# A causal attention block on one core: VectorE's four row maxima in a row, and the stacks of rotated rows issued from GpSimd's queue

### What is the reference?

```python
q = einsum('bsd,qd->bsq', x, wq)            # 16 heads of 64
kv_latent = einsum('bsd,ld->bsl', x, w_kv_down)
k = einsum('bsl,ql->bsq', kv_latent, w_k_up)
v = einsum('bsl,ql->bsq', kv_latent, w_v_up)
q = q * cos + _rotate_half(q) * sin
k = k * cos + _rotate_half(k) * sin
scores = einsum('bhsd,bhtd->bhst', q, k) / sqrt(64) + causal
probs = softmax(scores)
out = einsum('bhst,bhtd->bhsd', probs, v)
return einsum('bsq,dq->bsd', out, wo)
```

### What was edited?

Four edits in the order of work, none in what is computed.

1. DVE, iteration k: all four maxima of k+1 come first, then `turn(e)`, then the two transpositions of k, then `reciprocals(k)`. `row_max` gets a wait for the transposition that read its buffer two groups earlier, which stands ahead of it on the same engine.
2. PE, iteration k: `short_scores(k+1)` comes ahead of `rotary(e)`.
3. `stack(n, p)` for n of 1 and more moves from SP's loop to POOL's, behind `rotate(e)`: `stack(n, 0)` at k = 8n-4, `stack(n, 1)` at k = 8n-1. That is 14 stacks, 56 transfers.
4. The stacks of unit 0 stay on SP and get semaphores of their own (`in_first`), and the waits on `in_qk` count one less. SP waits for the last stacks at its end.

```diff
@@ the stacks of unit 0, SP @@
-                                     roped[n % 2][HALF * head:HALF * head + HALF, :, t, :]).then_inc(in_qk[p], 16)
+                                     roped[n % 2][HALF * head:HALF * head + HALF, :, t, :]).then_inc(in_first[p], 16)
@@ SP's loop @@
             for k in range(-1, GRPS):
-                n = unit_of(k + 3)
-                if (k + 3) % 8 == 0 and 1 <= n < UNITS:
-                    sp.wait_ge(rot_done, PIECES * (n + 1))
-                    stack(n, 0)
-                n = unit_of(k + 1)
-                if (k + 1) % 8 == 0 and 1 <= n < UNITS:
-                    sp.wait_ge(short_done, 2 * 8 * n)
-                    stack(n, 1)
                 if k >= 0 and k % 2:
                     exchange(k // 2)
...
@@ PE, long_scores @@
                 if k % 4 == 0:
-                    pe.wait_ge(in_qk[pair_of(k)], STACK * (unit_of(k) + 1))
+                    n, p = unit_of(k), pair_of(k)
+                    if n:
+                        pe.wait_ge(in_qk[p], STACK * n)
+                    else:
+                        pe.wait_ge(in_first[p], STACK)
@@ PE's loop @@
                     turn_slow(k)
+                if k + 1 < GRPS:
+                    short_scores(k + 1)
                 for e in pieces_at(k):
                     if k >= LAG + 1:
                         pe.wait_ge(scaled_done, 4 * (k - LAG - 1) + 2)
                     pe.wait_ge(rope_dve, e)
                     rotary(e)
-                if k + 1 < GRPS:
-                    short_scores(k + 1)
@@ DVE, row_max @@
                 if k >= 2:
                     dve.wait_ge(slow_pe, k - 1)
+                    dve.wait_ge(zig_done, 2 * (k - 2) + r % 2 + 1)
@@ DVE's loop @@
                     row_max(k + 1, 0)
                     row_max(k + 1, 1)
+                if k + 1 < GRPS:
+                    row_max(k + 1, 2)
+                    row_max(k + 1, 3)
+                for e in pieces_at(k):
+                    turn(e)
                 if k >= 0:
                     turn_fast(k, 0)
                     turn_fast(k, 1)
-                if k + 1 < GRPS:
-                    row_max(k + 1, 2)
-                    row_max(k + 1, 3)
-                if k >= 0:
                     reciprocals(k)
-                for e in pieces_at(k):
-                    turn(e)
@@ POOL @@
+            def stack(n, p):
+                for a in range(2):
+                    for t in range(2):
+                        head, at = 2 * p + a, HD * a + HALF * t
+                        pool.dma_start(qk[p][at:at + HALF, :, :],
+                                       roped[n % 2][HALF * head:HALF * head + HALF, :, t, :]).then_inc(in_qk[p], 16)
...
                 for e in pieces_at(k):
                     rotate(e)
+                n = unit_of(k + 4)
+                if (k + 4) % 8 == 0 and 1 <= n < UNITS:
+                    pool.wait_ge(rot_done, PIECES * (n + 1))
+                    stack(n, 0)
+                n = unit_of(k + 1)
+                if (k + 1) % 8 == 0 and 1 <= n < UNITS:
+                    pool.wait_ge(short_done, 2 * 8 * n)
+                    stack(n, 1)
```

More of the change, by code:

```diff
@@ L200, in block_kernel @@
         in_fast = [sem("in_fast0"), sem("in_fast1")]
+        in_first = [sem("in_first0"), sem("in_first1")]
         in_qk = [sem("in_qk0"), sem("in_qk1")]
@@ L264, in _ @@
             sp.dma_start(out_tiles[:, QB:, :], acc[:, QB:, :]).then_inc(stored, 16)
+            for p in range(PAIRS):
+                sp.wait_ge(in_qk[p], STACK * (UNITS - 1))
             sp.wait_ge(stored, 32)
@@ L847, in rotate @@
                     for p in range(PAIRS):
-                        pool.wait_ge(in_qk[p], STACK * (n - 1))
+                        if n == 2:
+                            pool.wait_ge(in_first[p], STACK)
+                        else:
+                            pool.wait_ge(in_qk[p], STACK * (n - 2))
                 x1, x2 = prod[:, e % 2, 0], prod[:, e % 2, 1]
```

### What does the profiler show before the change?

One profiled execution on the slowest core, in us unless ns is written; L12 is line 12 of the kernel. 1 busy time (PEld: TensorE's weight loads), 2 busy tenths in 40 slices (PEclk: granted clock), 3 DMA queues, 4 the chain that ended last, 5 costly groups with the idle time before them and its releaser, 6 DMA issues.

```text
span 584.9 us, 13186 instructions
## 1 busy us (share of the span) xinstructions
PE 521.5 (89%) x4658; PEld 367.0 (63%) x4658; DVE 440.9 (75%) x921; ACT 367.5 (63%) x972; POOL 194.9 (33%) x271
## 2 busy tenths in 40 slices
PE   3899999986699999999999999999999999888865
PEld 2657777653366766666666666666666766565554
DVE  5495546448798988989888989888998988777710
ACT  2364222245477776777777777777777777787742
POOL 2003404001133344444344444344443333222231
PEclk9699999998799999999999999999999999999997
DMA  9400003202577668877876887688768777787671
GB/s 276 124 1 2 0 1 74 71 2 61 120 180 178 166 150 190 197 170 165 197 184 148 188 183 178 156 194 199 195 143 183 184 166 176 181 191 166 149 168 37
DMA packets 41618, 83.26 MB, mean 142 GB/s; under 512 B 13633, under 2 KB 20689, under 8 KB 41425
## 3 DMA queue, kind: packets, MB, share of 16 engines
q1 hardware_dynamic: 38992, 80.97, 59.1%
q10 hardware_dynamic: 2560, 1.45, 0.8%
HBM read 5.84 MB, written 1.05 MB: 12 GB/s over the span
## 4 chain that ended last, share of the span: by engine, by line
PE 56%; DVE 14%; SPq 13%; issue 8%; ACT 5%; DMA 2%; DVEq 0%; ACTq 0%; POOLq 0%; POOL 0%
PE ps L387 19%; PE ps L429 12%; SPq L240 11%; DVE prob L777 7%; DVE zig L790 5%; PE ps L457 5%; PE ps L475 4%; PE ps L333 4%; PE ps L442 4%; ACT scaled L502 3%; SPq L228 2%; PE ps L303 1%; PE ps L412 1%; PE ps L459 1%; DMA acc<-x 1%
## 5 line engine op out<-in xcount | busy, mean ns | idle before, releaser
L777 DVE CUSTOM_DVE_ANT_0 prob<-ps,mask 128x1024 f32<-128x1024 f32 (+7 forms) x256 | 181.8, 746 | 59.2 <-PE ps L387 59.2
L599 ACT ACTIVATE prob<-prob,negmax 128x1024 f32<-128x1024 f32 (+7 forms) x256 | 196.2, 775 | 19.2 <-DVE negmax L777 19.1
L387 PE MATMUL ps<-qk 64*128 64x512 f32 (+3 forms) x768 | 162.2, 528 | 25.0 <-DVE negmax L777 24.2
L790 DVE STREAM_TRANSPOSE zig<-prob 128x896 f32<-128x896 f32 x128 | 134.5, 1089 | 2.8 <-DMA fastT<-zig 1.4
L851 POOL TENSOR_TENSOR roped<-prod 128x256 f32<-128x256 f32 x64 | 46.7, 729 | 245.7 <-DVE prod L668 245.7
L860 POOL TENSOR_TENSOR acc<-acc,scaled 128x256 f32<-128x256 f32 x128 | 93.7, 732 | 97.3 <-ACT scaled L502 92.2
L387 PEld LDWEIGHTS ps<-qk 64*128 64x128 f32 x768 | 64.5, 189 | 86.1 <-DVE negmax L777 42.1
L429 PEld LDWEIGHTS ps<-fastT,lat 128*64 128x64 f32 x1792 | 97.9, 138 | 31.5 <-issue 29.6
L429 PE MATMUL ps<-fastT,lat 128*64 128x128 f32 x1792 | 113.4, 278 | 4.6 <-issue 4.6
L502 ACT ACTIVATE scaled<-ps,rden 128x128 f32<-128x128 f32 x256 | 73.2, 368 | 54.9 <-PE ps L442 54.9
L668 DVE TENSOR_TENSOR prod<-ps,rope 128x1024 f32<-128x1024 f32 x64 | 76.7, 1198 | 0.0
(11 more groups left out here) (116 smaller groups left out, 441.9 us busy)
## 6 DMA issues: line engine op xcount, KB each, us to landing
fastT<-zig SPq DMA_DIRECT2D x512, 112.0 KB, 2.3
qk<-roped SPq DMA_DIRECT2D x64, 256.0 KB, 4.3
acc<-x SPq DMA_DIRECT2D x2, 512.0 KB, 5.7
rope<-c_rope SPq DMA_DIRECT2D x1, 1024.0 KB, 10.6
out<-acc SPq DMA_DIRECT2D x2, 512.0 KB, 3.4
wq_raw<-wq ACTq DMA_DIRECT2D x1, 512.0 KB, 6.8
wo_raw<-wo ACTq DMA_DIRECT2D x1, 512.0 KB, 7.9
sel_raw<-c_sel SPq DMA_DIRECT2D x1, 512.0 KB, 7.3
```

The source lines that it names most:

```text
L387: mm = nc.tensor.matmul(to, qk[p][half, 0, rows], qk[p][half, 1, lo:hi], start=True, stop=True)
L599: nc.scalar.activation(row, row, ACT.Exp, bias=negmax[:, col:col + 1], scale=-1.0, accum_out=den[:, col:col + 1]).then_inc(exp_done, 1)
L777: nc.vector.tensor_tensor_reduce(row_sb(k, r), row_ps(k, r), mask[:, S - width:], -1.0, 3e38, ALU.add, ALU.min, accum_out=negmax[:, col:co ...
L790: nc.vector.transpose(zig[k // 2 % 2][:, :, k % 2, a].rearrange("p c b n -> p b c n"), prob[k % 2][a][:, 0:FAST * P].rearrange("p (b c n) ...
```

### How long did it take before?

| | us |
|---|---|
| median of 3 runs | 585.74 (585.62 to 586.05) |
| the profiled execution | 586.7 |
| its span, first to last instruction | 584.9 |

### What happened to the run time?

Faster: a run takes 1.4% less time than it did.

| | before | changed |
|---|---|---|
| median of the runs, us | 585.62 (581.16 to 586.05) | 578.19 (571.87 to 579.59) |
| ratio, 95% interval | | 0.9857 [0.9819, 0.9895] |
| the profiled execution, us | 586.7 | 571.87, span 570.1 |

The change makes the kernel 1.4% faster, by 7.4 us of the medians (8.4 by the ratio), where I forecast 18.9. The time lies inside the range of 562 to 579, but outside the forecast's own, which ended at 571.

What follows compares the result with a forecast made beforehand. VectorE's loop of scores, maxima and transposes was taken to set the step: 10.7 + 8.9 + 2.5 - 0.9 - 2.3 = 18.9 us off 586.7, 567.8, given as 566.9 for the median. Own range 562.3 to 571; with two rivals 562 to 579.

Steps and rivals of the forecast that it cites:

- Order on VectorE, 10.7: 48 full steps: with transposes behind all four maxima, TensorE's own sequence bounds a step; 313.7 us against 324.4, 10.7 off.
- the tail's nine steps, 8.9: Nine last steps, without rotation: TensorE's sequence sets their length, 51.0 us against 59.9, 8.9 us off.
- The start, 2.5: Five first steps, without products, 35.9 us at clock 0.81: a gain between 0.5 and 4.7 us, taken as 2.5.
- If they share evenly, the exchange gets 108 GB/s for 9.7 us and ends some 3.7 us later: Stack on GpSimd's queue beside an exchange on SP's: both share the 16 engines, so the exchange ends 3.7 us later.
- The room is near nothing once per eight steps, but SP's queue is empty when it starts. No cost taken: Full steps, exchange beside a unit's second stack: needs 15.9 us of a 15.9 us window, so products lose nothing.
- 2.3 back (0 to 6): Tail: 4.5 exchanges and two stacks need 55.1 us against 51.0; with some 2 us of room, 2.3 us lost.
- The end ... is else unchanged: From 548.3 to 584.9 us, last exchange, products and output: nothing is reordered there, so no further change.
- 0.9 back: Tail and end: transposes end about 0.9 us later in their step, the last two exchanges start from that; 0.9 us lost.
- The price on POOL, no cost: Issuing stacks from GpSimd's queue: 0.63 to 1.8 us per transfer, 3.5 of 6.5 us free per step; cost zero.
- The slower rival: Issuing on POOL is dear: at 3 us per transfer, first stacks come 4.2 us late, 29 us in all, 596; chance 0.07.
- The exchange stands still while a stack moves: Rival: exchange needs 17.1 us where the window is 15.9, tail gives 6 back; 12.1 us less gained, 579; chance 0.12.
- forecast's last subtraction: Whole kernel: from 567.8 us for the profiled execution to the runs' median, 1.0 lower, given as 566.9 us.

Runs made afterwards that it cites:

- no_stacks: The changed kernel without its 14 later stacks (transfers and their waits left out, units 1 to 7 read unit 0's rows): 563.37 us, ratio 0.9632.
- After_drain: The changed kernel with a drain on GpSimd ahead of each unit's first stack and one at iteration 60, 8 in all: 575.65 us, ratio 0.9816.
- queue_only: The kernel before with only the stacks moved to GpSimd's queue, VectorE and TensorE keeping their old orders: 585.32 us, ratio 1.0009.
- again: The changed kernel run and profiled once more with no edit: 578.23 us, ratio 0.9898.

### Why was the prediction wrong, by its steps?

- **Order on VectorE, 10.7, and the tail's nine steps, 8.9: right.** Without stacks 11.2 and 9.1 came (313.2 and 50.8). A step is TensorE's sequence, read from rows of the tail.
- **The start, 2.5: too low.** 4.2 and 3.3 came, at clock 0.89 and 0.90 where it had been 0.81. Both lie between its bounds of 0.5 and 4.7.
- **"If they share evenly, the exchange gets 108 GB/s for 9.7 us and ends some 3.7 us later": right in size, and they don't share evenly.** In no_stacks the 32 exchanges took 9.4 to 10.8 us from first to last issue, the middle one 9.9; in the changed kernel the 14 beside a stack took 12.4 to 14.8, the middle one 13.2. But the packets of the trace show the stack ahead: its 1.05 MB moved in 5.4 to 7.4 us, at 142 to 195 GB/s, while the exchange got 53 to 89 (38 beside the last) of its 173. The two errors, a shorter time beside each other and a deeper loss in it, about cancel.
- **"The room is near nothing once per eight steps, but SP's queue is empty when it starts. No cost taken": this step failed.** I had 15.9 us needed in 15.9, beside the second stack of a unit, from typical lengths. Single exchanges are longer than the middle one, as issues of 1.2 to 2.0 us (1799 ns above) stand in 22 of the 32 before. The longest waits came beside the first stack: there the exchange needed 17.5 (202.8 to 220.3) in a window of 16.0 (to 218.84). The cost taken as nothing was 4.1 and 3.2 us in the middle (317.3 and 316.4 less 313.2).
- **Tail, "2.3 back (0 to 6)": this term was off most.** 6.8 and 8.2 us were lost (57.6 and 59.0 less 50.8), beyond the upper end. In the first 4.9 are waits of products, in the second 6.4 (3.9 and 2.5), and some 1.5 in each the products behind the longest, 3.25 and 3.18 us in place of 1.75, at half the clock. For a clock that falls after a wait there was no term.
- **"The end ... is else unchanged", with 0.9 back: it is 4.3 and 4.1 longer.** No_stacks' is 1.3 longer, so the 0.9 held. The drain adds 1.3; it was nowhere in the sum, as it is at the end of a queue that I had looked at only where it issues. The rest is open, below.
- **The price on POOL, no cost: right.** 0.53 us each, below the lower end, and no long scores waited for rows. The slower rival is out. The lock that the Trainium skill states (SBUF — State Buffer, section "SBUF: two separate sides") shows in none of the 56 issues: at most they took 694 ns, and the first packet of each of the 14 stacks moved 1.1 to 1.6 us behind its first issue. Whether an instruction of VectorE here takes both port pairs no run shows, so this does not speak against the page.
- **"The exchange stands still while a stack moves", 579: its time came, its mechanism only in part.** That the time came is luck: it had 8.4 us lost in the middle, where 3.2 to 4.1 were, and nothing at the end. The packets of the stack of 208.85 moved from 210.0 to 216.7, 6.7 us where 4.9 would do alone, and the exchange moved meanwhile at 55 GB/s, about a third of its pace: both moved, each more slowly. In the tail, where this rival had 6 us lost, 6.8 and 8.2 were. That both moved agrees with the Trainium skill (DMA: Bandwidth & Descriptors, section "Queues, rings and completion order"): a DMA engine takes turns between the rings that have work.

Summed over the loop and the end, as means of the two profiles: -3.8 - 7.5 - 1.6 + 4.2 = -8.7 us, and the medians have -7.4. (The forecast's last subtraction gives 566.8, where 566.9 stands; nothing hangs on it.) That the loop began 5.5 and 1.7 us earlier has nothing to do with the change (below).

What stays open: the rest of the loss at the end, some 1.6 us. After_drain's end was 37.5 us, 3.4 shorter than the changed kernel's, where the drain explains 1.2, and queue_only's, with the same 56 transfers, 37.7, so a part of that rest differs between executions and orders. Why a drain costs by the number of transfers no run here shows, nor why a stack gets more than half of what moves.

### What carries over to other kernels?

When a reordering shortens a step, lay every transfer that the step used to hide against the new window; a balance of nothing to spare is a loss, and an exchange's length must include its own irregular issues. A second queue takes away the standing in line, not the shared engines: spread a large transfer that isn't urgent over the steps ahead of it, and have its last part arrive with a step to spare (one step's shift of pair 1's made 48 us here; in the old order, where the stacks were hidden, spreading made the kernel 1.1% slower). And count what the end of the program pays for a queue: transfers from GpSimd's are paid for in its next drain, which was free in the loop of two of three kernels here, and never at the end.

### What did the runs show beside that?

PE's order in time at the start of the program, which the change doesn't touch, before, changed, and again:

```profile
20.04 7.11 PE L303 MATMUL ps<-tokenT,xT 128*128 128x80 f32 x32 [0.69 <-ACT xT L502]
26.95 5.81 PE L308 MATMUL ps<-xT,wdT 128*128 128x512 f32 x8
```

```profile
19.98 3.80 PE L298 MATMUL ps<-tokenT,xT 128*128 128x80 f32 x32 [0.69 <-ACT xT L501]
23.62 3.64 PE L303 MATMUL ps<-xT,wdT 128*128 128x512 f32 x8
```

```profile
19.75 7.11 PE L298 MATMUL ps<-tokenT,xT 128*128 128x80 f32 x32 [0.69 <-ACT xT L501]
26.65 4.36 PE L303 MATMUL ps<-xT,wdT 128*128 128x512 f32 x8
```

The same matmuls take 12.9, 7.4 and 11.5 us: each execution draws its own share of time at 1.2 GHz. Against the changed kernel's profile that is 5.5 us more before and 4.0 more in again, and their loops begin 5.5 and 3.8 us later, so it explains the loop's beginning nearly whole, and is nearly as much as the whole gain. So stretches of the loop were compared, not spans. TensorE's granted clock from 16 to 34 us reads 0.62, 0.91 and 1.00. The 1.00 of again is not to be trusted: the first record of the clock in that trace is at 28.1 us, and the 7.11 us above are those of the execution at 0.62. In the loop the clock fell where TensorE had just idled: after the 3.21 us at 483.85 its 28 matmuls took 3.25 us, after the 1.52 us at 220.36 their usual 1.75; in again they took 3.18 behind 3.87 us of idling and 1.75 behind 2.51.
